# GpSimd's weight splits and additions of gated beta, placed after the attention's first inverse deviations

## The diff under test

Only the numbers of the list of steps change. Most of them are renumberings; in the order of the steps only these move:

- weights low 2, 3 and 4 stood between the additions of gated beta 2 and 3, ahead of "z1 stats" 0; they now stand after "z1 stats" 1 and "order".
- the additions 0 and 1 stood before weights low 0 and after weights low 1; they now follow weights low 4, ahead of "z1 stats" 2.
- the additions 2 and 3 stood ahead of "z1 stats" 0; they now follow "x1" 1, ahead of "z2 stats" 2.
- weights low 5, 6 and 7 stood ahead of "z1 stats" 2; they now follow "z2 stats" 0, 1 and 2.

No other engine has a part in these steps, so the order on the other four engines stays as it was, and no instruction is added or removed.

```diff
-    "x + beta": (26, 44, 45, 50),
-    "aft": (36, 43, 64, 68),
-    "y": (41, 52, 79, 81),
-    "emb + bo": (49, 51, 60, 61),
-    "attention": (56, 65, 80, 87),
-    "z1 stats": (62, 63, 84, 86),
-    "n1": (66, 69, 85, 88),
+    "aft": (35, 42, 57, 61),
+    "y": (40, 45, 75, 77),
+    "emb + bo": (43, 44, 53, 54),
+    "attention": (49, 58, 76, 82),
+    "z1 stats": (55, 56, 79, 81),
+    "n1": (59, 62, 80, 83),
+    "x + beta": (66, 67, 101, 102),
...
-    "z2 stats": (91, 99, 109, 117),
-    "z2 times gamma": (93, 102, 113, 118),
-    "x1": (98, 103, 116, 121),
+    "z2 stats": (86, 95, 108, 117),
+    "z2 times gamma": (89, 99, 113, 118),
+    "x1": (94, 100, 116, 121),
...
-WEIGHTS_AT = {"band": 4, "exp": 10, "ew": 11, "gate low": 34, "order": 67, "rank": 144, "inverse": 152, "owners": 167}
-
-HI_AT = [23, 35, 38, 39, 53, 57, 58, 59]
-LO_AT = [32, 37, 46, 47, 48, 77, 78, 82]
+WEIGHTS_AT = {"band": 4, "exp": 10, "ew": 11, "gate low": 33, "order": 60, "rank": 144, "inverse": 152, "owners": 167}
+
+HI_AT = [23, 34, 37, 38, 46, 50, 51, 52]
+LO_AT = [31, 36, 63, 64, 65, 87, 96, 109]
```

More of the change, by code:

```diff
@@ L70 @@
     "keys and values": (7, 8, 19, 20),
[L71 to L74, removed]
-    "x + beta": (26, 44, 45, 50),
-    "aft": (36, 43, 64, 68),
-    "y": (41, 52, 79, 81),
-    "emb + bo": (49, 51, 60, 61),
-    "attention": (56, 65, 80, 87),
-    "z1 stats": (62, 63, 84, 86),
-    "n1": (66, 69, 85, 88),
[L82 to L86, removed]
-    "z2 stats": (91, 99, 109, 117),
-    "z2 times gamma": (93, 102, 113, 118),
-    "x1": (98, 103, 116, 121),
-    "xf": (105, 106, 123, 125),
-    "xf transposed": (108, 110, 129, 134),
+    "query": (12, 13, 39, 41),
+    "key maximum": (21, 22, 27, 28),
+    "ekv": (24, 26, 29, 30),
+    "ek and ekv transposed": (25, 32, 47, 48),
+    "aft": (35, 42, 57, 61),
[5 more added lines that the diff above has]
+    "x + beta": (66, 67, 101, 102),
+    "a": (68, 69, 85, 91),
+    "a + b2": (70, 71, 90, 106),
+    "feed forward 0": (72, 73, 92, 93),
+    "feed forward 1": (74, 78, 97, 98),
+    "feed forward 2": (84, 88, 103, 111),
+    "z2 stats": (86, 95, 108, 117),
+    "z2 times gamma": (89, 99, 113, 118),
+    "x1": (94, 100, 116, 121),
+    "xf": (104, 105, 123, 125),
+    "xf transposed": (107, 110, 129, 134),
     "xf low": (114, 115, 177, 275),
```

## The program it belongs to

```python
def _aft_local(emb, ...):
    q, k, v = emb @ wq + bq, emb @ wk + bk, emb @ wv + bv
    w = pos_bias * mask                      # |i - j| < 32
    ek, ew = exp(k - max_k), exp(w - max_w)
    num = einsum('tj,bjd->btd', ew, ek * v)
    den = einsum('tj,bjd->btd', ew, ek)
    return (sigmoid(q) * num / den) @ wo + bo

def _L0_xattn_ref(x, pos_encod, ...):
    emb = x + pos_encod
    a = _layer_norm(_aft_local(emb, ...) + emb, gamma, beta)
    ff = relu(a @ w1 + b1) @ w2 + b2
    return _layer_norm(ff + a, gamma, beta)

def reference(x, ctx_1024, g_xattn, g_ffn, ...):
    x = x + tanh(g_xattn[0]) * _L0_xattn_ref(_layernorm(x), ctx_1024, ...)
    x = x + tanh(g_ffn[0]) * _L0_ffn_ref(_layernorm(x), ...)   # top 2 of 8 experts
    return x
```

## Baseline

| | |
|---|---|
| median of 3 runs | 122.13 us (122.01 to 122.18) |
| the profiled execution, its own time | 122.23 us |
| its span in the profile | 120.5 us |
| mean granted TensorE clock | 0.993 of full speed |
| PE busy | 108.8 us (90%), 588 matmuls |
| DVE busy | 83.3 us (69%) |
| ACT busy | 61.9 us (51%) |
| POOL busy | 49.1 us (41%), 64 instructions |
| `ex_lo` split on POOL (L418) | 8 times, 10.0 us, 1270 ns each |
| inverse deviation on POOL (L412) | 16 times, 11.0 us, 693 ns each |

### One profiled run, no edit

The page is one execution under the profiler, slowest core; times in us unless marked ns, Lnnn a source line. Parts: engine busy times, 40 slices in busy tenths (PEclk is TensorE's granted clock), DMA queues, the critical chain, the costliest instruction groups (busy, mean ns, idle before and its releaser), DMA issues.

```text
span 120.5 us, 2049 instructions
## 1 busy us (share of the span) xinstructions
PE 108.8 (90%) x588; PEld 85.5 (71%) x588; DVE 83.3 (69%) x285; ACT 61.9 (51%) x154; POOL 49.1 (41%) x64
## 2 busy tenths in 40 slices
PE   5689799996999999999999998699999987999960
PEld 5577578983999779886768554478888865574640
DVE  0879899988966856997889986833435220629982
ACT  0254769949955689437241125347768662130400
POOL 1449145999424422420000077677710000377600
PEclk9999999999999999999999999999999999999997
DMA  3899992000000000002029812113894111012114
GB/s 102 241 292 288 377 421 120 5 0 3 0 0 0 0 5 0 0 0 90 0 71 308 317 33 68 44 59 77 85 60 95 44 45 50 22 48 61 44 24 174
DMA packets 8075, 11.06 MB, mean 92 GB/s; under 512 B 1416, under 2 KB 5512, under 8 KB 8064
## 3 DMA queue, kind: packets, MB, share of 16 engines
q1 hardware_dynamic: 6464, 8.87, 21.7%
q0 software_dynamic: 736, 1.51, 8.2%
q10 hardware_dynamic: 864, 0.56, 1.7%
HBM read 9.14 MB, written 1.79 MB: 91 GB/s over the span
## 4 chain that ended last, share of the span: by engine, by line
issue 29%; PE 28%; POOL 18%; DMA 11%; DVE 6%; SPq 3%; ACT 2%; POOLq 1%
POOL hr L433 9%; PE bank L1062 6%; PE bank L1076 6%; DMA ex<-experts_in 6%; POOL ex_lo L418 4%; POOL yg L440 3%; DMA cx<-ctx_in 3%; PE bank L987 3%; PE bank L989 3%; PE bank L988 3%; DMA yg<-y_dram,pos_id 2%; POOL x L425 2%; PE bank L1074 2%; PE bank L1226 1%; ACT n L833 1%
## 5 line engine op out<-in xcount | busy, mean ns | idle before, releaser
L433 POOL DMA_INDIRECT hr<-xf_dram,row_id x15 | 14.5, 964 | 19.6 <-DVE row_id L683 15.4
L925 ACT ACTIVATE hid<-bank 128x512 f32<-128x512 f32 (+1 forms) x17 | 9.6, 571 | 19.8 <-PE bank L989 13.6
L412 POOL TENSOR_TENSOR rstd<-ve,mhalf 128x2 f32<-128x2 f32 x16 | 11.0, 693 | 18.7 <-DVE ve L502 18.4
L1226 PE MATMUL bank<-hid,ex 128*128 128x512 f32 (+1 forms) x36 | 15.4, 549 | 0.3 <-DVE hid L724 0.3
L440 POOL DMA_INDIRECT yg<-y_dram,pos_id x8 | 7.6, 950 | 18.4 <-DMA y_dram<-ys 16.3
L724 DVE TENSOR_TENSOR hid<-hid,bank 128x512 f32<-128x512 f32 (+1 forms) x17 | 10.9, 652 | 5.5 <-PE bank L989 3.7
L987 PE MATMUL bank<-xfT_hi,ex_hi 128*128 128x512 f32 x32 | 14.4, 451 | 0.0
L706 DVE TENSOR_TENSOR bhid<-bhid,bank 128x256 f32<-128x256 f32 x15 | 6.3, 421 | 9.3 <-ACT bhid L904 9.1
L989 PE MATMUL bank<-xfT_hi,ex_lo 128*128 128x512 f32 x32 | 12.6, 393 | 0.0
L988 PE MATMUL bank<-xfT_lo,ex_hi 128*128 128x512 f32 x32 | 12.5, 391 | 0.0
L418 POOL TENSOR_TENSOR ex_lo<-ex,ex_hi 128x512 fp32r<-128x512 f32 x8 | 10.0, 1270 | 5.6 <-ACT ex_hi L822 5.6
(11 more groups left out here) (146 smaller groups left out, 247.8 us busy)
## 6 DMA issues: line engine op xcount, KB each, us to landing
ex<-experts_in SPq DMA_DIRECT2D x4, 768.0 KB, 9.2
pall<-p_dram SPq DMA_DIRECT2D x8, 256.0 KB, 4.8
x<-x_in SPq DMA_DIRECT2D x4, 128.0 KB, 3.0
cx<-ctx_in SPq DMA_DIRECT2D x4, 128.0 KB, 3.6
w<-w_in SPq DMA_DIRECT2D x2, 256.0 KB, 4.2
y_dram<-kv SPq DMA_DIRECT2D x8, 64.0 KB, 2.4
y_dram<-ys SPq DMA_DIRECT2D x7, 64.0 KB, 1.5
wa<-wa_in SPq DMA_DIRECT2D x1, 256.0 KB, 3.7
```

Source lines behind the costliest of these rows:

```text
L412: pool.tensor_tensor(rstd[:, norm, tok(b)], ve[:, norm, tok(b)], mhalf[:, :], ALU.pow).then_inc(rstd_done[norm], 1)
L433: pool.indirect_dma_start(gathered(j), None, xf_dram[:, :], bass.IndirectOffsetOnAxis(row_id[:, j:j + 1], 0)).then_inc(ld_chunk[j // CHUNK ...
L1226: mm = pe.matmul(y_bank(v, i)[:, tokens], ex[:, v, cut], hid[:, u % HID_SLOTS, tokens], start=(c == 0), stop=(c == ECH - 1))
```

## Timing with the edit

The kernel now needs 1.1% more time.

The changed kernel is slower: 123.60 us median (123.33 to 124.00, 5 runs) against 122.18 us (122.01 to 122.57, 5 runs) of the kernel before. The ratio is 1.0112, with a 95% interval of 1.0086 to 1.0137, or about 1.4 us. The profiled execution took 123.33 us.

A forecast was written before the change was run, and what follows sets the result against it. GpSimd's queue was taken to hold the kernel where the change acts. TensorE gains 0.3 us, VectorE's division chain 0.2, and the end moves by one of them, 0.2 to 0.3 us: 121.87 us, range 121.5 to 122.15.

The forecast's parts named there:

- TensorE's backlog: TensorE's queued work from its second pair of transposes (28.79 us) up to about 62 us; an earlier start should be passed on.
- The moved splits fall into later idle time of GpSimd; nothing on the path should wait: Claim that the moved weight splits, 1.27 us each, fit GpSimd's later idle time and delay nothing on the path.
- the tightest place: GpSimd's idle time ahead of the inverse deviations that start at 40.45 us, with an estimated 0.3 us to spare.
- The shorter queue ahead of the first inverse deviations: Attention's norm: GpSimd's queue emptied ahead of two inverse deviations; first shift 0.33 us earlier, second 0.2 to 0.25, TensorE gains 0.3.
- the foreseen part: Second shift, at 27.66 us before: its inverse deviation waits only for its variance, so it comes 0.2 to 0.25 us earlier.
- The stated way to a slower kernel: Second norm: late splits or slowed VectorE neighbours exhaust TensorE's backlog, 122.5 us; chance of slower by over 0.2%: 0.07.
- each of three: Three splits amid the second norm, each holding back an inverse deviation by 0.2 to 0.3 us.

## Review

### Why the prediction was wrong

**The cause of the slowdown.** Two weight splits (1.27 us each on GpSimd) now start 0.07 us before a pair of VectorE's gated additions `x1`, and one addition of each pair, whose two tensor inputs both lie in SBUF, is held until about the end of the split: 1.34 us in place of 0.34. Twice 1.0 us on a chain of VectorE and GpSimd instructions outruns TensorE's backlog, and TensorE then idles 1.24 us between 37.5 and 50.2 us. The measured change was 122.18 to 123.60 us. Beside 122.39 us of the kernel before, that kernel with these two splits alone moved took 123.54 us; the new kernel with all splits taken out of this stretch took 121.84 us; and with the splits left there, but one input of the held instruction taken from PSUM, 121.94 us.

**"The moved splits fall into later idle time of GpSimd; nothing on the path should wait": this step failed.** As a statement on GpSimd it held: some 0.3 us to spare was estimated at the tightest place, and in the kernel whose gated additions take one input from PSUM, and so aren't held, GpSimd was idle there for 0.43 us. But idle time of one engine was taken for free time. What mattered was what VectorE does in the 1.27 us beside each split: a pair of gated additions that took 0.61 us takes 1.60. The order makes the meeting certain, since the split is queued directly behind the inverse deviation for which the gated addition waits. Both start when that is done, and in the six meetings of this kind in three kernels' traces GpSimd came first by 0.07 to 0.08 us. A meeting with VectorE first wasn't seen.

**The shorter queue ahead of the first inverse deviations: right, but one step of it was wrong and one gain was missed.** The prediction counted on 0.3 us for TensorE, because ScalarE would run its four normalizations back to back from an earlier first shift, and on 0.2 to 0.25 us for the second shift. Both traces together give 0.46 and 0.45 us. The foreseen part for the second shift came out nearly as reckoned: it starts 0.98 us after the second variance's instruction (26.23 to 27.21) where it was 1.16 us (26.50 to 27.66), so 0.18 us. ScalarE, however, finished two normalizations and then waited for the second shift, so the foreseen part gave TensorE the same 0.18 us and not 0.3. The other 0.27 us had already been gained ahead of that variance (26.23 against 26.50), a term that the prediction lacked; the last section shows where it most likely comes from. So that TensorE gained at least the 0.3 us forecast is owed to this term, and by luck. With the splits out of the way the gain reached the end, as the prediction had it: 121.84 us, 0.45% less than 122.39 us of the kernel before beside it.

**The stated way to a slower kernel: half right, much too small.** It named splits that start late in GpSimd's queue, or slow VectorE's neighbours, and gave each of three 0.2 to 0.3 us and 122.5 us for the whole, without working out what one meeting costs. Only two of the three held anything, by 1.0 us each. The profile before had numbers for it: the bias of the keys, an instruction on 128x1 elements with its inputs in SBUF, took 1.20 us beside a split and 0.22 us elsewhere.

```profile
15.73 1.27 POOL L418 TENSOR_TENSOR ex_lo<-ex,ex_hi 128x512 fp32r<-128x512 f32 x1 [3.35 <-ACT ex_hi L822]
...
15.82 1.20 DVE L535 SCALAR_TENSOR_TENSOR kbias<-kneg,cols 128x1 f32<-128x1 f32 x1
```

It ended at 17.02 us, the split at 17.00. So a hold lasts about as long as what is left of the other engine's instruction, and two of those with no cover would have been 2 us.

**TensorE's backlog as cover: over-rated.** The forecast relied on a TensorE that is busy without a gap to 62 us. After the held pairs and the held shift (0.99 + 0.99 + 0.51 us, less the 0.46 of the earlier start, so 2.03 us) the transposes of the second batch's `xf`, its normalized input to the experts, started 1.15 us late (47.50 against 46.35). So the backlog hid about 0.9 us there. The first expert product started 1.28 us late (50.22 against 48.94), and the median grew by 1.4 us.

### What to carry to other kernels

When work is moved on GpSimd, look at what VectorE executes in the same stretch, not only at whether GpSimd is idle. Here elementwise instructions with two SBUF inputs stood still beside GpSimd's splits and additions, and did so inside their own duration (1.34 us for 0.34), where no view of waits shows it. The sign is a maximum far above the median in the durations of one line, and busy time that grows with the same number of instructions. Don't queue long GpSimd work directly behind the small result that VectorE is waiting for; put it beside instructions with an input in PSUM, or beside ones that your own trace shows unheld, such as the reciprocals here (0.95 us either way). One input alone is no safe sign: two kinds of `tensor_scalar` were held too, as the next section shows.

### What the runs showed of the hardware that was not expected

If the first of the pair is the held one, it ended 0.15 us after the split did (39.69 against 39.54 us), less than its own 0.34 us, so part of its work overlaps the end of the hold. Short instructions are held too: a shift of 128x2 elements took 0.67 us beside an addition, and 0.16 us alone. The Trainium skill, "SBUF — State Buffer", section "Who interferes with whom", says that a VectorE instruction with two SBUF inputs contends with a GpSimd instruction that reads SBUF, that whichever issues first keeps the shared ports for its whole instruction and the other blocks fully, and that one with at most one SBUF input outside the two-port modes does not contend. The traces agree on what contends: beside a split the pair took 1.60 us with both inputs in SBUF and 0.61 us with one in PSUM. GpSimd was first in every meeting read here, so the other order isn't shown. VectorE's reciprocals (one input) took 0.95 us beside the splits and 0.95 us without them.

The kernel before paid for the same thing elsewhere. At 11.6 us of its timeline GpSimd's first addition of gated beta met VectorE's normalization of another batch:

```profile
11.61 0.77 POOL L425 TENSOR_TENSOR x<-x,tbeta 128x256 f32<-128x256 f32 x1
11.70 1.01 DVE L522 TENSOR_SCALAR emb<-x,mv,rstd 128x128 f32<-128x128 f32 x2
```

In the changed kernel that addition is gone from here:

```profile
11.89 0.60 DVE L522 TENSOR_SCALAR emb<-x,mv,rstd 128x128 f32<-128x128 f32 x2
```

The pair takes 0.60 us in place of 1.01. These instructions (`tensor_scalar`) have one tensor input; the same section of the Trainium skill counts `tensor_scalar` among those that can take a two-port mode, and so contend, when their operands allow it. That agrees with the 1.01 us, and with another `tensor_scalar`: the addition of epsilon at 25.20 us, on 128x2 elements beside a split, took 0.46 us before and 0.17 us after. The first of the two is the likely source of the 0.27 us gained ahead of the variance at 26.23 us. Counted from the statistics that VectorE starts when a part of `x` arrives (7.83 us before, 8.00 us after, so the arrival hid part of the gain), that variance's instruction came after 18.67 us in the kernel before and 18.56 us in the one with two splits moved, which both have this addition beside the pair, and after 18.23 to 18.25 us in the four kernels that don't. No run moved this addition alone.

One kind of meeting didn't hold anything, although by the quoted section it should have. In the kernel before, the shift at 27.00 us, with two SBUF inputs, took 0.16 us although the second of two inverse deviations ran on GpSimd from about 26.95 to 27.63 us; it reads 128x2 elements from SBUF. The kernel with two splits moved shows it again, with 0.16 us at 27.36 us. What makes an inverse deviation different from the splits stays open.
